# The addition of the rotary position coding of queries and keys: GpSimd in two halves instead of VectorE in one operation

### Which function is being tuned?

```python
def _layer(x, wqkv, qs, ksc, wo, lg, lb, w1, b1, w2, b2):
    b, n, _ = x.shape
    h = shift_token(x)
    qkv = h @ wqkv
    q, k, v = jnp.split(qkv, 3, axis=-1)
    to_heads = lambda t: t.reshape(b, n, HEADS, DIM_HEAD).transpose(0, 2, 1, 3)
    q, k, v = (to_heads(q), to_heads(k), to_heads(v))
    q = l2norm(q) * qs
    k = l2norm(k) * ksc
    q, k = rotary_xpos(q, k)      # x * cos * scale + rotate_half(x) * sin * scale
    o = local_attention(q, k, v)
    x = x + o.transpose(0, 2, 1, 3).reshape(b, n, INNER) @ wo
    h = layernorm(shift_token(x)) * lg + lb
    a, g = jnp.split(h @ w1 + b1, 2, axis=-1)
    return x + (a * jax.nn.gelu(g, approximate=False)) @ w2 + b2
```

### What does the change do?

VectorE no longer adds the two parts. GpSimd does it right after its sine multiplications of the same tile, in two operations of 128 x 512, queries first, then keys, and each counts up `rotated`. TensorE waits for the queries' half before its four transposes of queries, and for the keys' half before those of keys. VectorE, before it overwrites a buffer of `unit`, now waits for the sine multiplications that read it instead of for the addition.

```diff
@@ block.gpsimd
             def rotate_sin(n):
 
                 pool.wait_ge(unit_ready, n + 1)
-                after(pool, rotated, n)
+                after(pool, rotated, 2 * n)
                 for half in range(2 if n else 1):
                     sin_half(nc.gpsimd, n, half).then_inc(rope_step, 1)
+
+            def add_turned(n):
+
+                pool.wait_ge(cos_ready, n + 1)
+                if n == 0:
+                    pool.wait_ge(first_sin_ready, 1)
+                pool.wait_ge(rope_step, 2 * n + 1)
+                for w in range(2):
+                    cols = slice(w * INNER, (w + 1) * INNER)
+                    nc.gpsimd.tensor_tensor(turned[:, n % 2, cols], turned[:, n % 2, cols], turn_sin[:, cols], ALU.add
+                                            ).then_inc(rotated, 1)
 
             pool.wait_ge(table_ready, 9)
             for n in range(TILES):
                 rotate_sin(n)
+                add_turned(n)
@@ block.tensor
                 turn_space_free(0)
                 keep_warm(idle, ps_t0)
-                pe.wait_ge(rotated, n + 1)
                 for half, name in enumerate("qk"):
                     if half:
                         turn_space_free(half)
+                    pe.wait_ge(rotated, 2 * n + half + 1)
@@ block.vector
             def unit_qk(n):
                 dve.wait_ge(norm_step, 3 * n + 3)
-                after(dve, rotated, n - 1)
+                after(dve, rope_step, 2 * (n - 1) - 1)
...
-            def add_turned(n):
-
-                dve.wait_ge(cos_ready, n + 1)
-                if n == 0:
-                    dve.wait_ge(first_sin_ready, 1)
-                dve.wait_ge(rope_step, 2 * n + 1)
-                nc.vector.tensor_tensor(turned[:, n % 2, :], turned[:, n % 2, :], turn_sin[:, :], ALU.add
-                                        ).then_inc(rotated, 1)
...
             for s in range(1, TILES):
-                add_turned(s - 1)
                 if s >= 4:
                     gated_hidden(s - 4)
...
-            add_turned(TILES - 1)
             add_out(TILES - 3)
```

### Where does the old version spend its time?

How to read it: one execution, slowest core, us unless ns; L and a number is a source line. 1 busy time by engine, 2 the same in 40 slices (tenths; PEclk the granted TensorE clock), 3 DMA queues, 4 the chain that set the end, 5 groups by cost and what they waited for, 6 DMA issues and landing times.

```text
span 282.9 us, 6197 instructions; the slowest of 8 cores (277.6 to 282.9 us)
## 1 busy us (share of the span) xinstructions
PE 251.5 (89%) x2361; PEld 135.8 (48%) x2361; DVE 223.8 (79%) x373; ACT 195.7 (69%) x399; POOL 42.4 (15%) x81
## 2 busy tenths in 40 slices
PE   8597859989998999999988977898999999999975
PEld 3453112222222222223343644786777767767864
DVE  3347959999999999911158898899999999997652
ACT  2156006788999889988745343896887978848883
POOL 3000010101101101082000233123033030230000
PEclk9779979999999999999999999999999999999998
DMA  5308331062533510000003201000011010110000
GB/s 135 116 18 280 100 101 35 3 208 75 150 67 101 148 49 4 23 4 8 3 2 89 63 0 40 2 0 3 2 38 39 2 40 2 38 41 2 0 22 23
DMA packets 13956, 14.70 MB, mean 52 GB/s; under 512 B 3097, under 2 KB 10945, under 8 KB 13921
## 3 DMA queue, kind: packets, MB, share of 16 engines
q1 hardware_dynamic: 13063, 14.04, 17.8%
q10 hardware_dynamic: 864, 0.27, 0.4%
HBM read 8.44 MB, written 2.85 MB: 40 GB/s over the span
## 4 chain that ended last, share of the span: by engine, by line
DVE 40%; PE 31%; ACT 10%; issue 7%; DMA 6%; SPq 3%; ACTq 1%; DVEq 0%
DVE half_max L1484 23%; PE big L707 5%; DMA bias<-in_biases 3%; PE big L694 3%; SPq L447 2%; DVE top L1606 2%; PE big L942 2%; PE big L844 2%; PE big L896 2%; DVE turned L1588 2%; DVE norms L1556 2%; PE big L873 2%; DMA k_rows<-parts 2%; DMA k_stack<-k_rows 1%; DVE sim_probs L1612 1%
## 5 line engine op out<-in xcount | busy, mean ns | idle before, releaser
L1484 DVE TENSOR_REDUCE half_max<-big 128x2 f32<-128x1024 f32 x80 | 91.5, 1219 | 3.8 <-PE big L651 3.7
L1202 ACT ACTIVATE probs<-big 128x512 f32<-128x512 f32 (+1 forms) x160 | 79.9, 557 | 12.1 <-PE big L694 10.3
L694 PE MATMUL big<-q_stack,k_stack 51*128 51x512 bf16 (+1 forms) x256 | 46.9, 287 | 2.5 <-DMA q_stack<-max_rows 1.6
L651 PE MATMUL big<-k_stack,q_stack 48*128 48x512 bf16 x160 | 40.6, 387 | 8.1 <-DVE half_max L1484 3.8
L707 PE MATMUL big<-probs,v_slots 128*16 128x290 f32 x512 | 43.3, 412 | 0.3 <-ACT probs L1202 0.2
L406 POOL TENSOR_TENSOR turn_sin<-unit,table 128x512 f32<-128x512 f32 x19 | 24.7, 1318 | 99.7 <-DVE unit L1577 99.7
L694 PEld LDWEIGHTS big<-q_stack,k_stack 51*128 51x128 bf16 x256 | 14.3, 94 | 35.4 <-ACT probs L1202 31.0
L844 PE MATMUL big<-wqkv,x_in 128*128 128x512 f32 x40 | 19.2, 602 | 2.5 <-DVE unit L1577 2.2
L707 PEld LDWEIGHTS big<-probs,v_slots 128*16 128x16 f32 x512 | 8.6, 94 | 23.7 <-issue 19.7
L660 PE MATMUL big<-identity_bf 128*128 128x512 bf16 x57 | 17.9, 399 | 0.3 <-DVE sim_probs L1612 0.3
L651 PEld LDWEIGHTS big<-k_stack,q_stack 48*128 48x128 bf16 x160 | 9.2, 93 | 17.0 <-DVE half_max L1484 8.2
(11 more groups left out here) (186 smaller groups left out, 456.2 us busy)
## 6 DMA issues: line engine op xcount, KB each, us to landing
v_mix<-v_aug SPq DMA_DIRECT2D x20, 130.0 KB, 2.3
wqkv<-in_L_ffn_wqkv SPq DMA_DIRECT2D x2, 768.0 KB
k_stack<-k_rows SPq DMA_DIRECT2D x14, 96.0 KB
q_stack<-q_rows SPq DMA_DIRECT2D x14, 60.0 KB
k_rows<-parts SPq DMA_DIRECT2D x2, 384.0 KB, 3.5
w<-in_L_ffn_w SPq DMA_DIRECT2D x1, 682.0 KB
rope<-in_rope SPq DMA_DIRECT2D x1, 640.0 KB
x_tok<-in_x SPq DMA_DIRECT2D x2, 256.0 KB, 5.9
```

The lines of the kernel that those rows point to most:

```text
L651: mm = nc.tensor.matmul(ring[t % 2][:, a, :], q_stack[rows, p, q * P:(q + 1) * P], k_stack[rows, p, half * CH:(half + 1) * CH], start=True ...
L694: mm = nc.tensor.matmul(ps_score[at % BANKS][:, cols], k_stack[rows, p, kt * P:(kt + 1) * P], q_stack[rows, p, own], start=True, stop=True)
L1202: nc.scalar.activation(dst, src, ACT.Exp, scale=ATT_SCALE).then_inc(bank_read, 1)
L1484: nc.vector.tensor_reduce(half_max[:, p % 2, half, :, q], ring[t % 2][:, :, :], AX.X, ALU.max).then_inc(ring_read, 1)
```

### How fast was the old version?

| | |
|---|---|
| time, median of 3 executions | 284.53 us (281.88 to 284.86) |
| span of the profiled execution, slowest core (core 7) | 282.9 us (the cores: 277.6 to 282.9 us) |
| PE (TensorE matmul) busy | 251.5 us, 89% |
| DVE (VectorE) busy | 223.8 us, 79% |
| ACT (ScalarE) busy | 195.7 us, 69% |
| POOL (GpSimd) busy | 42.4 us, 15% |
| granted TensorE clock, mean of core 7 | 0.978 |

### What was expected?

In full steps VectorE would end up waiting for TensorE, whose work is nearly seamless. A gain of 1.4 to 2 us less 1.3 to 1.4 lost left 0 to 0.7 gained: 284.2 us, 8 in 10 between 281.6 and 286.4.

### Did it help?

The kernel now needs 1.4% more time.

The changed kernel takes 287.40 us (median of 4 executions, 286.21 to 288.15) against 283.42 us (median of 4, 281.88 to 284.86) for the kernel before: ratio 1.0136, 95% interval 1.009 to 1.018. It is 4.0 us slower.

What follows compares the result with a forecast made beforehand.

Steps and rivals of the forecast that it cites:

- Lost while the pipeline fills: Addition at 167.44 us, on the chain: keys come some 1.3 us later, queries' transposes hide 0.6; 0.6 to 0.7 lost.
- Gained: VectorE gains 0.1 to 0.2 us in each of six full steps, up to 0.8 once in filling: 1.4 to 2.
- Lost at the end: Last tile, transposes on the chain: keys' half ready near 258.3 us instead of wanted at 257.6; 0.7 us lost.
- Hidden in the full steps: In a full step keys are ready at 247.0 us and TensorE comes to them at 247.3, so the delay is hidden.
- The rival named for slower: GpSimd's additions stretched beside VectorE's work, keys late every step, 0.5 us in ten: 288 us; slower by over 1%: 0.11.

### Why was the prediction wrong?

Forecast was a gain of 0 to 0.7 us, 284.2 us with a range to 286.4; it became 287.4, 4.0 us or 1.4% slower than the kernel before (283.42 us). Below, a step is the time from one `unit` to the next. The first four steps, in which the pipeline still fills, are told apart from the five full ones behind them and from the stretch from the last `unit` to the end.

**The main cause.** GpSimd does the two halves one behind the other, 1.27 us each, so the rotated keys are ready 2.6 us after the cosine product where VectorE's single addition had them ready after 1.3 (second tile, core 3). In the first four tiles and in the last nothing hides this: TensorE waits for the keys, 0.55, 0.60, 0.60 and 0.14 us in the first four tiles and 0.60 in the last (core 3). With the addition put back on VectorE for those five tiles alone, and left on GpSimd for the other five, the kernel took 282.63 us, 0.9984 of the kernel before (interval 0.9949 to 1.0019). All of the loss that the times can show is there. On a core at full clock the first four steps grow by 0.60, 0.84, 0.79 and 0.27 us and the last stretch by 1.1.

**Lost while the pipeline fills: the term that was mis-sized.** The prediction took the chain to pass through the keys once, in the second tile, at 0.6 to 0.7 us. The size was about right for one tile; the count was wrong. It happens in four tiles in a row, 2.5 us on a core at full clock. The missed link is that late keys make the next tile late. One path is ScalarE's program order. It copies the keys out before it inverts the norms of the next tile, so the next tile's `unit` starts 1.1 us behind the keys' copy, in the kernel before as well as in the changed one. Each tile then adds its own delay. The chain of the kernel before showed the links: copies of queries and keys, logarithm, exponential, `unit`. With ScalarE told to invert the norms first, the next `unit` came 1.0 us earlier (8.45 us after the first one instead of 9.45); but about half of it was lost at once, as VectorE waited for the similarities, which need the same keys. That is the second path. After four steps only 0.4 us of the 3.0 had been won back on the mean over the cores, so ScalarE's order alone does not carry the loss.

**Gained: the step that failed.** 1.4 to 2 us were taken as a gain, 0.1 to 0.2 us in each of six full steps and up to 0.8 once in the filling. The five full steps gave back 0.1 us together (57.19 to 57.08), and the filling, taken as a whole, none. VectorE does come 0.17 us earlier to the addition of the output projection in a full step, as forecast, but then stands 0.16 us before the inverted norms that ScalarE delivers, behind a copy of keys whose time TensorE sets. Ten additions off VectorE, 12.2 us of its work, turned into waiting. The kernel with only the five middle tiles on GpSimd shows it too: it is as fast as the one before, not faster.

**Lost at the end.** Forecast 0.7 us for the last tile. The trace has 0.74 us up to the end of the similarities, and it stays 0.74 down to the last copy of output rows (31.68 us after the last `unit` instead of 30.94). With the last tile alone of these five on GpSimd the stretch was 0.80 us longer than with it on VectorE. This term was right. Another 0.37 us appear behind that last copy in the changed kernel (2.48 us to the end instead of 2.11) and not in that one. A packet of 8 KB of the instruction queue lies beside the last output rows in the changed kernel, from about 0.5 us behind the copy on. In the eight kernels profiled, all cores of the four with the longer end have it there and none of the other four; no run moved it alone, so this cause is likely and not shown.

**Hidden in the full steps.** Right: TensorE's eight transposes run in one piece there. The margin is small. With the keys 1.27 us later still, TensorE waited 0.9 to 1.1 us for them in a full step, and the step grew by 1.1 us on cores at full clock: only some 0.2 us had been to spare.

**The clock, a second cause that had no term.** Where TensorE waits more in the first steps, its granted clock falls to the lower level (1.2 GHz) for a while on 7 of 8 cores, against 2 of 8 before. (In two other kernels with the addition on VectorE for the first four tiles it was 1 and 4 of 8.) The mean over the cores loses 0.5 us more in the first four steps than a core at full clock does (42.27 - 39.26 = 3.0 against 2.5). With idle matmuls in those waits no core fell, and the mean from the first `unit` to the end went from 133.5 to 133.0 us, although the fourth step grew by 0.3. The times do not show this half microsecond (285.74 us, ratio 1.0124, interval 0.9966 to 1.0282); it rests on one profile of each kernel. The Trainium skill, page "TensorE: Matmul & The Clock Gate", section "What's actually happening", says that the clock is throttled by default and released by activity; the traces agree, with 7 cores down when TensorE waits and none when it is kept busy.

**The rival named for slower.** GpSimd stretched by VectorE's work beside it was given as the way to 288 us. The time came near, by another way: the median addition took 1.274 us, no more than its sine product. Only when VectorE was made to add the keys' half beside GpSimd's queries' half did GpSimd take 1.77 us, and that kernel took 285.62 us.

The parts make up the whole, on the mean over the cores: 2.5 us in four filling steps, 0.5 us of clock, 0.74 and 0.37 us at the end, 0.1 us given back: 4.0 us. Against the forecast, the filling cost 1.8 to 1.9 us more than its 0.6 to 0.7, the gain of 1.4 to 2 us came out at 0.1, and 0.5 us of clock and 0.37 us at the end stood in no term.

### What carries over to other kernels?

When work moves from a busy engine to a slower one, look at each phase by itself. The steady steps may hide the longer latency and gain nothing, while the filling and draining, where the same result is waited for, pay it in full, and pay it once for every tile until another engine is the limit. Before counting such a delay once, follow it over one turn: if the next tile's work stands behind the late one, by a program order on some third engine or by a result that it waits for, the delay repeats. Here the keys' copy stood ahead of the next norms, and VectorE waited for similarities that need the keys; opening the first path alone won back little. An addition kept on the fast engine at both ends and moved in between cost nothing here that the times show (ratio 0.9984), and gained nothing. An engine at nine tenths busy need not be the limit: ask what its next wait will be when it arrives earlier.

### What did the runs show of the hardware?

GpSimd needs 1.27 us for an f32 addition of 128 x 512, VectorE 0.69; both from SBUF. When both ran at the same time GpSimd took 1.77 us and VectorE kept 0.69. The same shows in the first tile of the kernel before, where GpSimd's sine product took 2.23 us beside VectorE's cosine product instead of 1.26.

It goes the other way too. In the changed kernel VectorE's addition of one column of factors to 128 x 580 f32 in SBUF, which runs beside GpSimd's first addition, took 1.61 us; in the kernel before, with GpSimd idle, 0.52, and 0.52 again with the first four tiles' additions back on VectorE. GpSimd's addition kept its 1.27 us. And the small clip of the norms (128 x 16) took 0.57 us instead of 0.17 once (0.45 to 0.57 on the eight cores), when it met a GpSimd addition. Core 3 of the changed kernel:

```profile
156.00 1.61 DVE L1704 TENSOR_SCALAR x_t<-x_t,gated_b 128x580 f32<-128x580 f32 x1
156.03 2.71 POOL L582 TENSOR_TENSOR turned<-turned,turn_sin 128x512 f32<-128x512 f32 x2 [0.68 <-DVE turn_sin L406]
```

Neither lay on the chain, since the norms that follow stood waiting for ScalarE (1.48 us in the first tile). So "an engine beside it slows it down" is to be looked for on both sides, by the durations of single operations.

In the changed kernel the first three steps are 0.6 to 0.8 us longer at the same work of TensorE, and its granted clock dropped to 1.2 GHz on 7 of 8 cores there. With the old first steps it dropped on 7 of 24 (eight cores each of the kernel before and of the two with VectorE for the first four tiles: 2, 1 and 4). With idle matmuls in the waits it dropped on none.

A packet of 8 KB of the instruction queue beside the last 72 packets of output rows went with an end that is 0.37 us longer, in four kernels out of eight.
